# Gated cross-attention and eight-expert layer on one core: more of the text added inside ScalarE's tanh

## The edit

`summed` gives other numbers of units to DVE. No other line is changed.

```diff
             if q == 0:
-                return n, n - (1 if n == CG and k in DIRECT0 else 0)
-            return n, n - (3 if k < 6 else 1 if k < 14 else 0)
+                own = (3, 3, 3, 2, 2)[k] if k < 5 else 1 if n == CG and k in DIRECT0 else 0
+            else:
+                own = 3 if k < 10 else 1 if k < 14 else 0
+            return n, n - own
```

## The computation

```python
txt  = ctx @ Ws                    # [2, 77, 256]
feat = layernorm(x) @ W            # [2, 1024, 256]
h    = tanh(txt[:, None] + feat[:, :, None] + b)   # [2, 1024, 77, 256]
att  = softmax(h @ w, masked)      # over the 77 text vectors
t    = att @ ctx
x    = x + tanh(g0) * (tanh(t @ Wcw) * layernorm(x) + tanh(t @ Wcb))
p    = softmax(layernorm(x) @ router.T)            # [2048, 8], top 2 kept
y    = sum over the two experts e of p_e * (gelu(layernorm(x) @ w1[e].T) @ w2[e].T)
out  = x + tanh(g1) * y
```

## The kernel as it stood

| | us |
|---|---|
| median of 3 runs | 578.42 |
| lowest and highest | 577.87, 579.97 |
| the profiled execution's own time | 579.2 |
| its span in the trace | 577.1 |
| busy PE / DVE / ACT / POOL | 518.5 / 355.9 / 354.0 / 112.1 |
| direct units (L572) / units summed by DVE (L884) | 91 / 525 |

### Profiler output for the unedited kernel

The page is one execution under the profiler, slowest core; times in us unless marked ns, Lnnn a source line. Parts: engine busy times, 40 slices in busy tenths (PEclk is TensorE's granted clock), DMA queues, the critical chain, the costliest instruction groups (busy, mean ns, idle before and its releaser), DMA issues.

```text
span 577.1 us, 10197 instructions
## 1 busy us (share of the span) xinstructions
PE 518.5 (90%) x3432; PEld 334.1 (58%) x3433; DVE 355.9 (62%) x1176; ACT 354.0 (61%) x314; POOL 112.1 (19%) x96
## 2 busy tenths in 40 slices
PE   7887979667799878989979999999999999999993
PEld 5432323102255434545534555788899999999993
DVE  4889998899984899995799985375111111111110
ACT  1678999989999998999989997231111111111110
POOL 2000000050001161201251111145322122212222
PEclk9688989777899999999999999999999999999998
DMA  4101960045422046233237443359666666665541
GB/s 130 38 0 26 384 257 0 1 151 185 155 76 82 10 152 193 56 120 105 70 109 208 140 136 101 93 155 271 213 184 184 182 182 182 182 182 182 173 98 21
DMA packets 32831, 77.47 MB, mean 134 GB/s; under 512 B 4471, under 2 KB 25591, under 8 KB 26647
## 3 DMA queue, kind: packets, MB, share of 16 engines
q1 hardware_dynamic: 24848, 67.22, 34.2%
q0 software_dynamic: 7344, 9.72, 9.3%
q10 hardware_dynamic: 599, 0.02, 0.1%
HBM read 60.65 MB, written 16.29 MB: 133 GB/s over the span
## 4 chain that ended last, share of the span: by engine, by line
PE 59%; DVE 22%; ACT 13%; DMA 3%; issue 2%; POOL 0%; SPq 0%; DVEq 0%; POOLq 0%
PE h_ps L713 20%; PE y_bank L725 20%; PE rho L678 13%; DVE hbuf L884 11%; ACT hbuf L566 8%; ACT hbuf L572 3%; PE misc L658 3%; PE xsT_bank L667 2%; PE xsT_bank L701 1%; DMA xs<-row_scratch 1%; DMA hgT<-in_x 1%; ACT hgT L595 1%; DMA out<-y_sb,meta 1%; DVE rows L943 1%; DVE stats L851 1%
## 5 line engine op out<-in xcount | busy, mean ns | idle before, releaser
L566 ACT ACTIVATE hbuf<-hbuf 128x2048 f32<-128x2048 f32 (+2 forms) x160 | 247.2, 1593 | 33.0 <-DVE hbuf L884 32.3
L884 DVE TENSOR_SCALAR hbuf<-featT,txtb 128x512 f32<-128x512 f32 x525 | 216.1, 480 | 19.7 <-PE rho L678 18.6
L678 PE MATMUL rho<-hbuf,wpad 128*32 128x512 f32 x1232 | 175.3, 649 | 37.3 <-ACT hbuf L572 26.4
L713 PEld LDWEIGHTS h_ps<-xsT,w_st 128*128 128x128 f32 x1280 | 148.9, 192 | 28.3 <-issue 26.0
L713 PE MATMUL h_ps<-xsT,w_st 128*128 128x128 f32 x1280 | 154.8, 277 | 2.2 <-issue 1.4
L725 PE MATMUL y_bank<-w_sb,hgT 128*128 x640 | 149.7, 384 | 1.7 <-DVE y_sb L1056 1.7
L595 ACT ACTIVATE hgT<-h_ps 128x1024 f32<-128x1024 f32 x40 | 40.7, 1019 | 163.2 <-PE h_ps L713 163.1
L725 PEld LDWEIGHTS y_bank<-w_sb,hgT 128*128 128x128 f32 x640 | 117.4, 190 | 36.3 <-issue 22.5
L510 POOL DMA_INDIRECT out<-y_sb,meta x40 | 66.3, 1657 | 300.1 <-DVE y_sb L1056 160.9
L678 PEld LDWEIGHTS rho<-hbuf,wpad 128*32 128x32 f32 x1232 | 30.1, 113 | 124.2 <-ACT hbuf L572 54.6
L1042 DVE COPY xsT<-xsT_bank 128x256 f32<-128x256 f32 x40 | 16.9, 422 | 81.6 <-PE xsT_bank L701 81.6
(11 more groups left out here) (131 smaller groups left out, 189.4 us busy)
## 6 DMA issues: line engine op xcount, KB each, us to landing
w_st<-in_w SPq DMA_DIRECT2D x40, 1024.0 KB, 4.9
w_sb<-in_w SPq DMA_DIRECT2D x8, 1024.0 KB, 14.0
xs<-row_scratch SPq DMA_DIRECT2D x40, 132.5 KB, 4.7
row_scratch<-pad SPq DMA_DIRECT2D x33, 132.5 KB, 21.6
x_res<-in_x SPq DMA_DIRECT2D x4, 512.0 KB, 5.9
out<-x_res SPq DMA_DIRECT2D x4, 512.0 KB, 3.5
hgT<-in_x SPq DMA_DIRECT2D x3, 512.0 KB, 3.6
out<-y_sb,meta POOLq DMA_INDIRECT x40, 6.3
```

What stands on the lines that cost most here:

```text
L566: ins = s.activation(h, h, ACT.Tanh)
L678: ins = t.matmul(rho[q % 2][32 * j:32 * j + 32, :], wpad[:, c, 31 - r:63 - r], hbuf[:, k % HB, j, :], start=(k == 0), stop=(last and c == ...
L713: ins = t.matmul(h_ps[:, k * P:(k + 1) * P], w1_st[:, par, c, k * P:(k + 1) * P], xsT[:, c, :], start=(c == 0), stop=(c == DC - 1))
L884: ins = v.tensor_scalar(hbuf[:, k % HB, j:j + 1, :], featT[:, c, q:q + 1, :], txtb[:, c, bb, CG * r + j:CG * r + j + 1], None, ALU.add)
```

## On the chip

Run time went down by 1.2%.

| | before | after |
|---|---|---|
| median, us | 578.62 (4 runs, 577.87 to 579.97) | 571.54 (4 runs, 570.56 to 574.44) |
| ratio after/before | | 0.988, 95% interval 0.9855 to 0.9903 |
| profiled execution: time, span | 579.2, 577.1 | 574.4, 572.4 |

The changed kernel is 7.1 us faster. It also scatters more: measured again with six runs beside eleven of the kernel before, it had 572.94 against 578.50 (ratio 0.9898, 0.9873 to 0.9923), with runs from 570.62 to 575.75. The two sets of the changed kernel together have a median of 572.7, so its gain is between 5.6 and 7.1 us.

A forecast was written before the change was run, and what follows sets the result against it. The prediction took DVE to bound the stretches where units are moved; -0.4 (start), -1.3, -2.4 and -2.3 (quarters 1 to 3) sum to -6.4 us, so the median 578.42 becomes 572.0, range 569.5 to 576.0.

The forecast's parts named there:

- forecast's mechanism: DVE bounds the stretches where units are moved; ACT pays for added units from its own waits first; total -6.4 us.
- A: Rival: DVE still keeps the pace in blocks 6 to 13, gains about 1.0 a quarter; 575.2 us, chance 0.18.
- B: Rival: ACT is the real bound, so its added 6.4 us stands at the end; 584.8 us, chance 0.06.
- C: Rival: gains by block 13 are waited for again at an expert tile; no net gain, 578.4 us, chance 0.07.
- The prices: One to three direct units adds 0.37 us to ACT per block, 0.185 a unit; each sum takes DVE 0.40.
- Quarters 1, 2 and 3: Blocks 6 to 13: fewer ACT waits for DVE bring block 13 earlier; taken as -1.3, -2.4 and -2.3 us.
- PE would take over from block 9 on: Quarter 3: PE begins block 9 1.8 us earlier, then runs through and limits block 13's gain to 2.3 us.
- exp_router: Block 6: it would come at 286.8 us, its input `top2` at 286.04, a cover of 0.8 us.
- The -0.4 for PE's block 0: Start of quarter 0: PE begins block 0 0.4 to 0.5 us earlier, then leads; taken as -0.4 us.
- are hidden by PE: Quarter 0: ten units moved in blocks 1 to 4 lie ahead of DVE's 2.49 us wait, so they bring nothing.
- Case D: Rival: PE, starting sooner, keeps full clock in quarter 0 and saves 3.7 us in all; 568.3 us, chance 0.06.
- Hand the shift on: After block 13, full ACT, or ACT and PE, pass the gains on; the expert work shifts with the blocks.

The follow-up runs named there:

- e1: Changed kernel, but units moved only in blocks 6 to 9 of quarters 1 to 3, quarter 0 as before; 571.55 us against 578.50.
- e3: Changed kernel with three direct units also in blocks 10 to 13 of quarters 1 to 3, 24 units more; 575.64 us.
- e7: Changed kernel with `exp_router` in quarters 2 and 3 placed after block 6's third direct unit; 572.75 us.
- e2: Kernel before with only the units of blocks 0 to 4 of quarter 0 moved; 576.22 us against 578.50.
- f4: Kernel before, no unit moved, with eight unread filling matmuls ahead of PE's block 0; 578.58 us against 578.90.
- f2: Changed kernel with unread filling matmuls in later PE gaps: 11 ahead of quarter 1's block 24, 6 and 4 ahead of quarter 2's blocks 8 and 9; 569.20 us.
- f3: Changed kernel with filling matmuls both ahead of PE's block 0 and in the later gaps of quarters 1 and 2; 569.05 us.
- f1: Changed kernel with eight unread filling matmuls ahead of PE's block 0 only; 571.85 us against 578.90.
- e9: Changed kernel, but quarter 3 keeps its numbers of units of before; 574.41 us.

## Afterwards

### Why the prediction was right, point by point

**The total.** 572.0 was predicted, 571.54 measured, and 572.94 when measured again; both lie in the range. The forecast's mechanism held, and its rivals A, B and C fell: ACT paid from its waits (e1, e3), and the gain did not vanish behind them. That the number is so near is in part luck. The start was worth more than worked out, and the stretches behind block 13, taken as rigid, lost some; the two errors have opposite signs. In the profiled pair itself, where the start happened to be at half clock, 6.4 us were forecast (572.8) and 4.8 came (574.4), 4.7 of it in the span: 0.26 at the start, 1.28, 2.51 and 2.01 in the quarters, 2.21 lost behind quarter 1's block 13, and 0.81 behind quarter 3, where nothing was forecast.

**The prices.** Quarter 1's stretch with no wait takes 15.38 us against 15.34 worked out, and the added unit costs 0.185 us, which e3 shows again as 1.1 us for three blocks. That part was exact.

**Quarters 1, 2 and 3.** On ACT -1.3, -2.4 and -2.7 us were worked out, 1.28, 2.51 and 2.35 measured. For quarter 3 as a whole -2.3 was taken and 2.0 measured: the step that PE would take over from block 9 on was right, the 1.8 us by which it begins block 9 earlier came out as 1.38 (296.60 less the 1.84 by which the quarter began earlier, against 299.82). The wait ahead of block 8 that was to stay at 0.4 us is 0.61.

**exp_router.** It had cover, as said: ACT did not wait at it. Placed after the block's last unit it costs 0.2 us a quarter (e7).

**The start.** The -0.4 for PE's block 0 is there (17.13), and in the first profile the start of quarter 1 gained 0.26. But alone this part measured -2.3 us (e2). The sentence that failed is that the ten units of blocks 1 to 4 (they are nine) "are hidden by PE": they are only while PE runs at half clock. When the clock returns sooner, DVE's norm would be the next to be late, and the moved sums take it out of the way (e2, f4). Case D had the clock, but as an alternative to the forecast and without its link to these units. Its 1.9 us for routing and transposes is also mis-worked: by the ratio that it names, 3.58 and 1.97 us become 3.1 together, so 2.5. Term mis-sized: -0.4 for -2.3. The traces show the clock as one reason; how much of the 2.3 us it accounts for stays open, and beside the other part of the change the start shows no gain at all in the totals (e1).

**What lies behind.** "Hand the shift on" was too simple. After quarter 1's stretch 2.2 us were lost in both profiles of the changed kernel, and up to 2.1 behind quarter 2's in others, each time behind a gap of PE. The parts measured apart, -7.0 (e1) and -2.3 (e2), sum to -9.3, and the whole has -5.6 to -7.1; the losses between the stretches are of the size of the difference. f2 and f3, which take them away, reach 569.2 and 569.05, that is -9.7 and -9.85. That the losses account for all of it is not shown, as only one execution of each kernel has a profile.

**Open.** Why both profiles of the changed kernel lose the 2.2 us in quarter 1, and how often its runs do; why the part behind quarter 3 varies by 1.5 us; whether quarter 1 with blocks 8 and 9 only, which the table puts 0.4 us lower, adds to f3. It wasn't tried.

### What to carry to other kernels

Give work from a full engine to one that waits for it only as far as its waits reach: sum the waits in the stretch, subtract the added time, and stop where the two are equal; here eight units a quarter paid, and eight more cost 1.1 to 1.5 us of ACT's time a quarter and gave nothing. A gap of some us in PE's work can be worth filling with matmuls that nobody reads, if heavy matmuls follow: the later fills took about 3 us off (f2), the one at the start alone nothing that can be told (f1, f4). f3 is the best version found, 569.05 us, 1.7% below before. And read a kernel by stretches between fixed points: most repeated to 0.02 us where totals moved by five, and those that did not showed where to look.

### What was not expected of the hardware

The granted clock fell to half behind gaps of PE of 3.07 us (after) and of 1.70 and 1.29 us one behind the other (e1), in the middle of busy stretches, and the same 16 matmul records cost 3.78 us instead of 2.05 when they met it. It did not always fall: e9, with the same code and gaps of 1.69 and 1.29 us in quarter 2, has 1.00 from 204 to 214 us. Filling matmuls of 2.72 us kept it at 1.00 through the long gap. The kernel before kept its runs within 3.6 us in every set, while the changed kernel's spread over 5.2 us, though it computes the same on PE.
